# Three transfers for the three parts of query and key, each with a wait of its own

### What does this kernel compute?

```python
h = _rms(x, n1_w)
heads = lambda w_: (h @ w_.T).reshape(B, T, HEADS, HD).transpose(0, 2, 1, 3)
q = _rms(heads(wq), qn_w)
k = _rms(heads(wk), kn_w)
v = heads(wv)
scores = jnp.einsum('bhqd,bhkd->bhqk', q, k) * HD ** (-0.5)
```

### What does the change do?

The one transfer of a batch becomes three of one part each, every one issued behind its own part. Each part gets its own pair of semaphores. The rounding of the high part waits for the high store of two batches before, that of the middle part for the middle store, and the low subtraction for the low store. In the program of the queue a step holds, in this order, the middle store of one batch, the high store of the next, the low store of the first, the store of the values and the early loads, which wait for all three stores of their batch.

```diff
--- before.py
+++ after.py
@@ -516,7 +516,7 @@
     qk_ready, v_ready, sq_ready, mean_ready = sem("q_qk_ready"), sem("q_v_ready"), sem("q_sq_ready"), sem("q_mean_ready")
     rroot_ready, qn_ready, v1_ready = sem("q_rroot_ready"), sem("q_qn_ready"), sem("q_v1_ready")
     high_ready, rest_ready, mid_ready, low_ready = sem("q_high_ready"), sem("q_rest_ready"), sem("q_mid_ready"), sem("q_low_ready")
-    stored, v_stored = [sem("q_stored0"), sem("q_stored1")], [sem("q_v_stored0"), sem("q_v_stored1")]
+    high_stored, mid_stored, low_stored, v_stored = ([sem(f"q_{x}_stored{p}") for p in range(2)] for x in ("high", "mid", "low", "v"))
     q_bank, k_bank, mean_bank, hT_bank, v_bank = bank[0:2], bank[2:4], bank[4:6], bank[6], bank[7]
     headmean = const_part(const, "headmean")
     stack, values = scratch
@@ -528,24 +528,26 @@
             sp.dma_start(values[bass.ds(b, 1), :, :].rearrange("a p n -> (a p) n"),
                          v1[:, p, :, :, :].rearrange("p t n c -> p (t n c)")).then_inc(v_stored[p], 16)
 
-        def store(i, p):
-            b = 2 * i + p
-            sp.wait_ge(low_ready, b + 1)
-            sp.dma_start(stack[bass.ds(b, 1), :, :, :, :].rearrange("a c k r n -> (a r) c k n"),
-                         parts[:, p, :, :, :]).then_inc(stored[p], 16)
+        def store(i, p, c, ready, stored):
+            b = 2 * i + p
+            sp.wait_ge(ready, b + 1)
+            sp.dma_start(stack[bass.ds(b, 1), c:c + 1, :, :, :].rearrange("a c k r n -> (a r) c k n"),
+                         parts[:, p, c:c + 1, :, :]).then_inc(stored[p], 16)
 
         def load_first(i, p):
             at = 2 * i + p - 1
             if 0 <= at < len(FIRST_LOADS):
                 b, hf, par = FIRST_LOADS[at]
-                sp.wait_ge(stored[b], 16)
+                for stored in (high_stored, mid_stored, low_stored):
+                    sp.wait_ge(stored[b], 16)
                 load_heads(nc, sp, attn, stack, b, b, hf, (par,))
                 if (hf, par) == (1, 1):
                     sp.wait_ge(v_stored[b], 16)
                     load_values(nc, sp, attn, values, b, b)
 
-        pipeline(sp, STAGES, (6, store), (4, store_v), (6, load_first), lead=B)
-        for s in stored + v_stored:
+        pipeline(sp, STAGES, (6, lambda i, p: store(i, p, 1, mid_ready, mid_stored)), (5, lambda i, p: store(i, p, 0, high_ready, high_stored)),
+                 (6, lambda i, p: store(i, p, 2, low_ready, low_stored)), (4, store_v), (6, load_first), lead=B)
+        for s in high_stored + mid_stored + low_stored + v_stored:
             sp.wait_ge(s, B // 2 * 16)
 
     def on_vector(dve):
@@ -610,6 +612,7 @@
         def low(i, p):
             b = 2 * i + p
             pool.wait_ge(mid_ready, b + 1)
+            pool.wait_ge(low_stored[p], 16 * i)
             nc.gpsimd.tensor_tensor(parts[:, p, 2, :, :], rest[:, p, :, :], parts[:, p, 1, :, :], ALU.subtract).then_inc(low_ready, 1)
 
         def normalise(i, p):
@@ -653,11 +656,12 @@
 
         def high(i, p):
             act.wait_ge(qn_ready, 2 * i + p + 1)
-            act.wait_ge(stored[p], 16 * i)
+            act.wait_ge(high_stored[p], 16 * i)
             nc.scalar.activation(parts[:, p, 0, :, :], qn[:, p, :, :], ACT.Copy).then_inc(high_ready, 1)
 
         def mid(i, p):
             act.wait_ge(rest_ready, 2 * i + p + 1)
+            act.wait_ge(mid_stored[p], 16 * i)
             nc.scalar.activation(parts[:, p, 1, :, :], rest[:, p, :, :], ACT.Copy).then_inc(mid_ready, 1)
 
         pipeline(act, STAGES, (6, mid), (4, roots), (5, high), (3, squares), (2, copy_hT))
@@ -696,7 +700,7 @@
 
         pipeline(pe, STAGES, (4, means), (3, project), (2, turn))
 
-    handed.update(qn_ready=qn_ready, low_ready=low_ready, stored=stored + v_stored)
+    handed.update(qn_ready=qn_ready, low_ready=low_ready, stored=high_stored + mid_stored + low_stored + v_stored)
     return on_sync, on_vector, on_gpsimd, on_scalar, on_tensor
 
 
```

### What did one profiled run look like?

The page is one execution under the profiler, slowest core; times in us unless marked ns, Lnnn a source line. Parts: engine busy times, 40 slices in busy tenths (PEclk is TensorE's granted clock), DMA queues, the critical chain, the costliest instruction groups (busy, mean ns, idle before and its releaser), DMA issues. The chain is left out here.

```text
span 1444.4 us, 35007 instructions
## 1 busy us (share of the span) xinstructions
PE 1242.2 (86%) x10568; PEld 818.2 (57%) x10568; DVE 1117.3 (77%) x3540; ACT 946.2 (66%) x1895; POOL 619.5 (43%) x834
## 2 busy tenths in 40 slices
PE   5857775999999999999987999999999576778996
PEld 3533332445555445445436888888888332556885
DVE  6878767989888888989815788888887758857773
ACT  7857663777777777778773656555556487626663
POOL 5778763344443344434332232322322460046764
PEclk9979985899999999999997999999999787788999
DMA  8004553022222122212100000000000000000111
GB/s 223 2 25 147 200 178 108 27 68 71 74 69 66 57 64 67 74 62 71 43 2 1 1 1 1 1 0 0 0 1 1 1 1 1 1 1 1 38 33 47
DMA packets 49425, 66.04 MB, mean 46 GB/s; under 512 B 6451, under 2 KB 38966, under 8 KB 49334
## 3 DMA queue, kind: packets, MB, share of 16 engines
q1 hardware_dynamic: 49334, 64.94, 14.2%
HBM read 40.28 MB, written 23.86 MB: 44 GB/s over the span
## 5 line engine op out<-in xcount | busy, mean ns | idle before, releaser
L1039 DVE TENSOR_REDUCE a_neg<-bank 128x1 f32<-128x512 f32 (+3 forms) x768 | 409.9, 595 | 57.6 <-PE bank L922 47.2
L902 PE MATMUL bank<-Q,K 51*128 51x256 bf16 (+3 forms) x1024 | 171.2, 306 | 16.9 <-DMA Q<-a_shiftT 14.7
L909 PE MATMUL bank<-K,Q 48*128 48x512 bf16 (+3 forms) x1024 | 165.7, 313 | 18.3 <-DVE bank L1032 9.6
L922 PE MATMUL bank<-maskb,identb 64*128 64x128 bf16 x2048 | 147.2, 223 | 0.0
L922 PEld LDWEIGHTS bank<-maskb,identb 64*128 64x128 bf16 x2048 | 113.8, 99 | 36.5 <-issue 5.7
L902 PEld LDWEIGHTS bank<-Q,K 51*128 51x128 bf16 x1024 | 54.0, 94 | 109.4 <-issue 23.6
L1313 ACT ACTIVATE e_G<-bank 128x512 f32<-128x512 f32 x112 | 65.4, 599 | 73.6 <-PE bank L1268 73.6
L909 PEld LDWEIGHTS bank<-K,Q 48*128 48x128 bf16 x1024 | 56.8, 95 | 83.8 <-DVE a_neg L1039 48.0
L1283 PEld LDWEIGHTS bank<-down,e_H 128*128 128x128 f32 x768 | 93.1, 191 | 4.0
L1348 POOL TENSOR_TENSOR X<-X,e_z 128x512 f32<-128x512 f32 (+1 forms) x16 | 24.6, 1538 | 163.3 <-DVE e_z L1466 163.3
L1013 ACT ACTIVATE q_rest<-bank 128x384 f32<-128x384 f32 (+1 forms) x192 | 73.7, 458 | 29.3 <-PE bank L902 29.3
(11 more groups left out here) (316 smaller groups left out, 3249.8 us busy)
## 6 DMA issues: line engine op xcount, KB each, us to landing
qk_parts<-q_parts SPq DMA_DIRECT2D x16, 768.0 KB, 5.1
v_ones<-q_v SPq DMA_DIRECT2D x16, 432.0 KB, 5.7
V<-v_ones SPq DMA_DIRECT2D x16, 432.0 KB, 5.5
Q<-qk_parts SPq DMA_DIRECT2D x64, 96.0 KB
K<-qk_parts SPq DMA_DIRECT2D x64, 96.0 KB
X<-in_x SPq DMA_DIRECT2D x8, 512.0 KB, 6.9
Q<-qk_parts SPq DMA_DIRECT2D x64, 64.0 KB
K<-qk_parts SPq DMA_DIRECT2D x64, 64.0 KB
```

Source lines behind the costliest of these rows:

```text
L902: return nc.tensor.matmul(bank_of(("score", g, 2 * k + x, 0))[:, at:at + wide], K[rows, p, h // 2, kt * P:(kt + 1) * P], Q[rows, p, h // 2 ...
L909: return nc.tensor.matmul(bank_of(("max", g, 2 * k + x, 0))[:, at:at + wide], Q[rows, mp, h // 2, qt * P:(qt + 1) * P], K[rows, mp, h // 2 ...
L922: return nc.tensor.matmul(bank_of(("max", g, 2 * k + x, 0))[:, at:at + P], identb[rows, n, :], maskb[rows, n, :], start=False, stop=(n == 1))
L1039: nc.vector.tensor_reduce(out=neg[:, 1 - p, qt, x, pair:pair + nh], in_=bank_of(("max", g, 2 * k + x, 0))[:, 0:nh * wide].rearrange("p (h ...
```

### What were the times without the change?

| what | value |
|---|---|
| time, median of 3 runs | 1437.56 us (1437.06 to 1444.46) |
| the profiled execution's own time | 1446.1 us |
| its span in the trace | 1444.4 us |
| PE / DVE / ACT / POOL busy | 86% / 77% / 66% / 43% of the span |
| transfers `qk_parts<-q_parts`, 768 KB each | 16, median 5.1 us to landing |

### What happened to the run time?

The edit saved 0.5% of the run time.

The changed kernel takes 1434.05 us (median of 12 runs, 1428.5 to 1438.5), the kernel before 1439.24 us beside it (12 runs, 1437.06 to 1444.46). The ratio is 0.995 with a 95% interval of 0.9932 to 0.9968. It is faster by 5.2 us by the medians and by 4.6 to 9.8 us by the interval, where 13 were forecast, and it lies outside the range of 1416 to 1433.

The account below looks back on a forecast made before the run. The prediction took a loop through the store to set steps of 8.56 us, with GpSimd and VectorE binding next at 7.1: 9 x (8.56 - 7.1) = 13.1 us, so 1437.6 - 13 = 1424.5 us, range 1416 to 1433.

Parts of the forecast that it names:

- A loop through the store that sets the step: Layer's batch steps: each store's landing delays ScalarE's high rounding two batches later, setting steps of 8.56 us; the change opens it.
- What binds next: Layer's steps once the store loop is open: GpSimd and VectorE bind, at 7.1 us a step.
- Some contention stays: GpSimd and VectorE steps: taken as 7.1 us, above the 6.94 us seen between two early powers.
- The sum: Nine layer steps: 9 x (8.56 - 7.1) = 13.1 us gained, with nothing added for the waits behind those nine.
- the two more issues fit on the queue: Store queue: two additional issues per batch fit, at 0.42 us for today's one, since it idles some microseconds each step.
- the gain of the layer reaches the end: From layer to attention: first loads are there well before, so nearly all the gain reaches the end, 1437.6 - 13 us.
- None of the computing engines of the changed kernel waited for a transfer of the parts: Part stores: middle and low get waits of their own, but their transfers have more than a step to land.
- the prediction's strongest way to the other side: In-order queue: high-part wait holds up low store and loads, steps grow 0.5 us, about 1443 us; slower given 0.04.

### Why was the prediction too high on the gain?

The main cause: in the steady steps the wait for the store was not what set the pace. VectorE's float32 subtraction of the high part makes no headway while GpSimd's subtraction for the low part runs (started 0.46 us behind it, it took 2.81 us in place of 1.23). Low part, VectorE's subtraction, its statistics and GpSimd's power form a loop of 8.4 to 8.5 us that was there before the change and stayed. The eight steady steps took 68.64 us before and 67.64 us after. The gain of 5.2 us (0.995, 0.9932 to 0.9968) comes from the few places where the wait for the store was longer than that loop.

- **A loop through the store that sets the step: it exists and the change opened it, but it did not set the step.** The prediction took the steps of 8.56 us before as the price of this loop. Nine waits of ScalarE, 15.9 us, did go. But in the typical step before, the rounding of the high part ended 0.57 us before GpSimd's low part (183.69 against 184.26 us), and VectorE's subtraction ended 1.09 us after the low part either way. With three transfers and one common wait, ScalarE waited for 11.9 us again, and the eight steps took 67.72 us, the same. The loop binds where it is the longer one: with GpSimd's low subtraction moved behind its normalising operations, one transfer and one wait cost 12.9 us against three of each (1449.44 and 1436.51 us).
- **What binds next: the failed step.** The prediction named GpSimd and VectorE, and took 7.1 us a step from one interval of 6.94 us early in the layer. The measured step is 8.45 us over the eight steady ones, and 8.29 us over the nine of its sum (118.86 to 193.44 us). The interval of 6.94 belongs to steps in which VectorE's subtraction comes ahead of GpSimd's; the steady ones have it behind. "Some contention stays" was put at 0.16 us a step, and it is 1.5.
- **The sum.** 9 x (8.56 - 7.1) = 13.1 us. In its place the trace has 1.5 us for one more short step (6.94 against 8.41), 1.0 us for one step that a long wait had drawn out (9.50 us), and 3.7 us behind the last power (31.6 us to the end of the layer before, 27.9 after), where GpSimd makes no powers and nearly all of the last wait was on the path: 6.2 us. The prediction had set that last place at nothing, and it is the largest of the three. The wait is the longest of the nine in the kernel before:

```profile
201.25 1.06 ACT L657 ACTIVATE q_parts<-q_qn 128x1024 bf16<-128x1024 f32 x1 [3.61 <-DMA qk_parts<-q_parts]
```

- **The other claims.** That the two more issues fit on the queue held, and the queue's order cost the steady steps nothing: in the changed kernel the queue still waited 17.3 us for the low part in eight waits from 126 to 192 us, and with all loads taken out of the layer the eight steps took 67.60 us. That the gain of the layer reaches the end fits the medians (6.2 us in the layer, 5.2 of the whole), but single traces cannot show it: what stands behind the layer took 1215.4 us before and 1210.8 after. None of the computing engines of the changed kernel waited for a transfer of the parts, as forecast. That a wait on the queue would make the steps longer, the prediction's strongest way to the other side, did not happen.
- **Shown to be the cause:** with GpSimd's subtraction cut to half its columns (1.16 in place of 2.13 us) and the loads put off, each step fell by 0.97 us to 7.48. With the loads in place, the half cut gave 1427.4 us, and later steps then waited for stores of the values and of the middle part: below the loop of the two engines lies a limit by the queue and its transfers at about the same 8.4 us, which the sum did not have either. A store of the values took a median of 10.3 us to land there and 2.9 us with the loads put off.

The Trainium skill, "SBUF — State Buffer", section "SBUF: two separate sides", says that VectorE with two SBUF inputs and a GpSimd operation that reads SBUF take a shared pair of ports by an exclusive lock, and that whoever starts first keeps it for the whole instruction. The traces agree: the subtraction that starts 0.46 us behind GpSimd's ends 1.07 us after it, and where VectorE's starts 0.24 us ahead it is GpSimd's that takes 2.98 us in place of 2.12. The lock itself is not seen in a profile, only this timing.

### What carries over to other kernels?

A wait that an engine shows is worth only what the next operation behind it could have used: look whether that operation, once released, runs at its own length or is drawn out by something else (here 1.63 us in place of 1.23, ending a fixed 1.1 us after another engine's). Before pricing the step that remains, go through one steady step and not the first ones, list each operation's shortest and usual time, and treat the difference as a wait. When two engines shut each other out, an operation that nobody waits for can be on the critical path: its length and place are then what to change, and after that the landing of the stores.

### What did the runs show of the hardware?

- In the changed kernel VectorE's 128x1024 float32 subtraction of two SBUF tensors took 1.23 us alone and 2.81 to 3.12 us when it started 0.09 to 0.51 us behind GpSimd's of the same size; VectorE's operations on a bank and one SBUF tensor (L594, L595) stayed at 0.73 to 0.75 us, also while GpSimd's subtraction ran (121.36 us).
- The order in which the two engines arrive decides between steps of 6.94 and 8.4 us, by fractions of a microsecond. The changed kernel's timeline where it turns over:

```profile
120.22 1.23 DVE L602 TENSOR_TENSOR q_rest<-q_qn,q_parts 128x1024 f32<-128x1024 f32 x1 [0.16 <-issue]
120.46 2.98 POOL L616 TENSOR_TENSOR q_parts<-q_rest,q_parts 128x1024 bf16<-128x1024 f32 x1
...
126.22 1.11 DVE L573 TENSOR_SCALAR q_h<-X,q_moments,q_rstd 128x128 f32 x4 [0.51 <-issue]
...
127.40 2.12 POOL L616 TENSOR_TENSOR q_parts<-q_rest,q_parts 128x1024 bf16<-128x1024 f32 x1
...
127.60 3.00 DVE L602 TENSOR_TENSOR q_rest<-q_qn,q_parts 128x1024 f32<-128x1024 f32 x1 [0.26 <-issue]
```

  VectorE comes 0.24 us ahead in the first pair and 0.20 us behind in the second. Between them its program goes from the unrolled steps into the loop, and the gap ahead of L573 grows from 0.17 to 0.51 us. That this gap is what turns the order over is read from the trace and was not tried.
- Moving 209 GB/s left the eight steps as long as moving 151 GB/s (67.64 and 67.60 us), though a store of the values took a median of 7.8 us to land. When the step fell to 7.5 us, it took 10.3 us, and engines began to wait for stores.
